# Dropping narrow TensorE products that carry waits, and moving the response ahead of a tile's scores

**Profiler page.** How to read it: one execution, slowest core, us unless ns; L and a number is a source line. 1 busy time by engine, 2 the same in 40 slices (tenths; PEclk the granted TensorE clock), 3 DMA queues, 4 the chain that set the end, 5 groups by cost and what they waited for, 6 DMA issues and landing times.

```text
span 1253.7 us, 22098 instructions
## 1 busy us (share of the span) xinstructions
PE 1143.6 (91%) x7440; PEld 719.8 (57%) x7440; DVE 888.5 (71%) x1802; ACT 586.7 (47%) x1059; POOL 605.7 (48%) x595
## 2 busy tenths in 40 slices
PE   5899576799999999999999999999999999999985
PEld 2455444465666565656565656565656566665553
DVE  6765427495969696969696969696969687877543
ACT  3343042454545455545454545455454636364431
POOL 3213365546474646373737473737464655544110
PEclk9855577899999999999999999999999999999998
DMA  6323302001111212121202020212121212020000
GB/s 222 101 89 101 105 5 93 17 31 48 38 71 38 71 38 71 38 71 38 71 27 82 21 88 21 71 38 71 38 71 38 71 38 71 17 67 18 17 1 33
DMA packets 27607, 70.67 MB, mean 56 GB/s; under 512 B 4725, under 2 KB 11449, under 8 KB 27577
## 3 DMA queue, kind: packets, MB, share of 16 engines
q1 hardware_dynamic: 25528, 68.18, 15.9%
q0 software_dynamic: 2048, 2.10, 0.7%
HBM read 59.78 MB, written 10.49 MB: 56 GB/s over the span
## 4 chain that ended last, share of the span: by engine, by line
PE 61%; DVE 9%; issue 9%; ACT 8%; POOL 1%; DVEq 0%; POOLq 0%; ACTq 0%
PE ps_l L910 10%; PE ps_l L926 9%; PE ps_l L864 7%; ACT kbd L1235 6%; PE ps_s L793 5%; PE ps_l L883 5%; PE ps_l L874 5%; PE ps_l L804 4%; PE ps_o L816 3%; PE ps_l L847 2%; PE ps_l L939 2%; DVE fs L1019 2%; PE ps_l L900 2%; DVE xin L1157 2%; PE ps_s L788 2%
## 5 line engine op out<-in xcount | busy, mean ns | idle before, releaser
L926 PE MATMUL ps_l<-big,w 128*128 128x512 f32 x512 | 231.8, 596 | 0.0
L1360 POOL TENSOR_TENSOR fs<-fs,mx 128x1024 f32<-128x1024 f32 x64 | 127.3, 1989 | 169.2 <-DVE mx L1021 169.2
L1262 ACT ACTIVATE tz<-ps_l,tanh_b 128x512 f32<-128x512 f32 x128 | 88.1, 688 | 161.8 <-DVE big L1109 127.3
L926 PEld LDWEIGHTS ps_l<-big,w 128*128 128x128 f32 x512 | 94.7, 190 | 102.4 <-issue 98.9
L1109 DVE SCALAR_TENSOR_TENSOR big<-tz 128x512 f32<-128x512 f32 x128 | 120.4, 965 | 32.1 <-ACT tz L1263 31.6
L1355 POOL TENSOR_TENSOR fs<-fs,maskneg 128x1024 f32<-128x1024 f32 x64 | 134.0, 2118 | 0.0
L1019 DVE TENSOR_TENSOR fs<-ps_s,fs 128x1024 f32<-128x1024 f32 x64 | 77.8, 1216 | 63.1 <-PE ps_s L793 63.1
L1214 ACT ACTIVATE fs<-fs 128x1024 f32<-128x1024 f32 x64 | 67.7, 1058 | 116.2 <-POOL fs L1360 115.8
L1119 DVE SCALAR_TENSOR_TENSOR yt<-ps_l,cols,yt 128x512 f32<-128x512 f32 x32 | 24.0, 751 | 126.5 <-PE ps_l L926 126.5
L1219 ACT ACTIVATE ptr<-ps_l 128x512 f32<-128x512 f32 x128 | 69.6, 598 | 69.5 <-PE ps_l L804 69.5
L910 PE MATMUL ps_l<-hh,w1h 128*128 128x512 f32 x256 | 87.1, 421 | 3.0 <-DVE yt L1115 1.6
(11 more groups left out here) (223 smaller groups left out, 2336.8 us busy)
## 6 DMA issues: line engine op xcount, KB each, us to landing
fs<-in_fside SPq DMA_DIRECT2D x64, 512.0 KB, 4.2
xin<-in_x SPq DMA_DIRECT2D x32, 512.0 KB, 3.6
out<-xin SPq DMA_DIRECT2D x16, 512.0 KB, 2.6
w<-in_w SPq DMA_DIRECT2D x2, 1024.0 KB, 7.4
gel<-gout SPq DMA_DIRECT2D x16, 128.0 KB, 1.7
gcur<-gel SPq DMA_DIRECT2D x16, 128.0 KB, 2.0
wsel<-in_expert_w,gnow POOLq DMA_INDIRECT x64, 3.0
mask<-in_mask SPq DMA_DIRECT2D x1, 512.0 KB
```

Source lines behind the costliest of these rows:

```text
L926: last = mm(ps[:], w2[:, f, m * P:(m + 1) * P], big[:, f, :], start=(f == first), stop=(f == end - 1))
L1262: fn(tz[:, f % 2, 0, :], rb(f"w1_{f}"), ACT.Tanh, bias=tanh_b1[:, f:f + 1], scale=0.851)
L1360: gp.tensor_tensor(fs[i][:], fs[i][:], mx[:, i, :].unsqueeze(2).to_broadcast([P, H, S]), ALU.subtract).then_inc(*by_pool[i].step(f"sub{i}"))
```

**Old kernel.**

| what | value |
|---|---|
| median of three runs | 1255.4 us (1255.24 to 1255.42) |
| profiled execution, its own time | 1255.49 us |
| its span in the trace | 1253.7 us |
| TensorE (PE) busy | 1143.6 us, 91% |
| VectorE (DVE) busy | 888.5 us, 71% |
| ScalarE (ACT) busy | 586.7 us, 47% |
| GpSimd (POOL) busy | 605.7 us, 48% |
| chain that ended last, share of PE | 61% |
| stretch 640 to 705 us, PE busy of 65 us | 63.46 us, granted clock 1.00 |
| same stretch, DVE, ACT and POOL busy | 50.48, 33.72 and 36.25 us |

**Computes.**

```python
# 1: adapter (expert chosen per sequence), residual, layer norm
hidden = gelu(x @ down_W.T + down_b)
hidden = hidden @ expert_W[idx].T + expert_b[idx] + domain_emb[idx]
x = layernorm(hidden @ up_W.T + up_b + x) * gamma + beta
# 2: conditioned transformer layer, 16 heads of 16
x = ln(x) * (1 + scale) + shift
scores = einsum('bhqd,bhkd->bhqk', q / 4, k) + attention_bias
scores = where(src_mask, -inf, scores)
ctx = softmax(scores) @ v
x = x + (ctx @ Wo + bo)
x = x + gelu2((ln(x) * g2 + beta2) @ W1 + b1) @ W2 + b2
# 3: pairs of features rotated by theta and phi
# 4: gate from the pooled tokens, response of low rank
strength = sigmoid(relu(pooled @ gate_w1.T + b) @ gate_w2.T + b) * sigmoid(safety)
out = x + strength * ((x @ basis) @ basis.T[:, :R] @ resp_w.T + resp_b + safety_bias)
```

**Change tried.** The narrow products go. The waits of a tile's scores are put into a function of their own, `scores_ready`, which is called ahead of an instruction that already stands earlier in the order: the last product of the output projection (for the expert and tile 1), the first context product of the tile two before (tiles 2 and 3), and the response (tile 0 of the next group). The response is moved ahead of tile 0's scores on TensorE, and ahead of tile 0's softmax on VectorE. The expert product moves from bank 2 to bank 3.

```diff
         bank_of = dict(
-            y2r0=0, y2r1=2, wo0=1, wo1=0, ex=2, yr0=1, ...
+            y2r0=0, y2r1=2, wo0=1, wo1=0, ex=3, yr0=1, ...
...
-            def scores(i, s, j):
+            def scores_ready(i, s):
                 if i == 0:
                     pe.wait_ge(front_act.sem, front_act.at("k1", s))
...
                     pe.wait_ge(prev[0].sem, prev[0].at(*prev[1:]))
-                mm(ps_s[:, 0, 0:ST], ident[:], eps[:], start=True, stop=True)
+
+            def scores(i, s):
                 for c in range(KC):
...
             def context(i, s, j):
+                if i in (0, 1):
+                    scores_ready(i + 2, s)
                 if i == 0:
...
-            def expert(s, j):
-                ps = bank("ex", front_dve, "ex", s, j)
+            def expert_ready(s, j):
+                bank("ex", front_dve, "ex", s, j)
                 pe.wait_ge(g_in, (s + 1) * (16 * ST))
                 pe.wait_ge(gel_in, (s + 1) * 16)
-                mm(ps[:, ST * S:ST * S + ST], ident[:], eps[:], start=True, stop=True)
+            def expert(s):
+                ps = rb("ex")
                 for i in T:
...
-            def out_proj(s, j):
+            def out_proj(s, j, front, att):
                 pe.wait_ge(att_dve.sem, att_dve.at("cn1", s))
                 for m in range(KC):
                     ps = bank(f"wo{m}", post_dve, f"wo{m}", s, j)
                     for k in range(KC):
+                        if m == KC - 1 and k == KC - 1:
+                            if front: expert_ready(j + 1, j)
+                            if att: scores_ready(1, j)
                         last = mm(ps[:], wo[:, k, m * P:(m + 1) * P], cu[:, k, :], ...)
...
-                if post: out_proj(p, j)
-                if front: expert(f, j)
-                if att: scores(1, j, j)
+                if post:
+                    out_proj(p, j, front, att)
+                else:
+                    if front: expert_ready(f, j)
+                    if att: scores_ready(1, j)
+                if front: expert(f)
+                if att: scores(1, j)
...
-                if att: context(0, j, j); scores(2, j, j)
+                if att: context(0, j, j); scores(2, j)
...
-                if att: context(1, j, j); scores(3, j, j)
+                if att: context(1, j, j); scores(3, j)
...
                 if post: ff2(1, 0, p, j)
-                if front: scores(0, f, j)
+                if front: scores_ready(0, f)
                 if rear: response(r, j)
+                if front: scores(0, f)
                 if post: ff2(1, 1, p, j)
...
                 if post: ff2b(0, p)                 # VectorE
+                if rear: response(r)
                 if front: softmax(0, f)
-                if rear: response(r)
                 if post: ff2b(1, p)
```

More of the change, by code:

```diff
@@ L704, in build @@
         bank_of = dict(
-            y2r0=0, y2r1=2, wo0=1, wo1=0, ex=2, yr0=1, yr1=2, x2r0=3, x2r1=2, ta0=3, tb0=0, up0=1, up1=0, proj=2,
+            y2r0=0, y2r1=2, wo0=1, wo1=0, ex=3, yr0=1, yr1=2, x2r0=3, x2r1=2, ta0=3, tb0=0, up0=1, up1=0, proj=2,
             ta1=3, tb1=0, hr0=1, hr1=3, g1=0, g2=1, w1_0=3, w1_1=1, w1_2=0, w1_3=1, ta2=3, tb2=2, w1_4=0, w1_5=3,
```

**Predicted.** The prediction took TensorE to bound the loop: 1255.4 us, less 23.2 us for the narrow products removed, plus 4 us for exposed weight loads, gave 1236 us, with a range of 1230 to 1246.

**After the run.**

| what | before | after |
|---|---|---|
| median | 1255.41 us (four runs, 1255.24 to 1256.06) | 1237.04 us (four runs, 1233.98 to 1238.11) |
| profiled execution, its own time | 1255.49 us | 1238.11 us |
| its span in the trace | 1253.7 us | 1236.3 us |
| TensorE instructions x, busy | 7440, 1143.6 us | 7280, 1121.2 us |
| one round of the loop | 64.65 us | 63.46 us |

The account below looks back on a forecast made before the run.

Parts of the forecast that it names:

- TensorE bounds the loop, so the products' time comes off the end: Steady stretch: TensorE busy 63.46 of every 65 us, few waits of 0.27 to 0.5 us, so time removed shortens the kernel.
- A narrow product costs 0.31 us ahead of scores and 0.21 us ahead of the expert product, 23.2 us in all: TensorE's stream: start-to-start steps price 64 removed products at 0.31 us and 16 at 0.21 us, 23.2 us saved.
- Weight loads of the first products will show, at 0.05 us for each of the 80, and cost 4 us: First score product must load its own weights, part of which may show: 0.05 us for each of 80, 4 us back.
- VectorE and ScalarE have slack to follow: Engines beside TensorE: both were claimed to have slack to follow; no size was given.
- The waits that move earlier will nearly all be met: Waits carried by earlier TensorE instructions should nearly all be met; two contexts a round late by 0.3 us would slow it.
- The margin that was worked out: Tile 2's sum on VectorE ends about 767.4, the context product carrying the wait starts 768.83: 1.4 us margin.
- the 1 us feared: About 1 us of the 1.4 us margin goes when TensorE runs ahead, but VectorE moves ahead as well.
- The response ahead of tile 0's scores is free, and the wait of 0.47 us stays: First tile's scores: the response's bank waits for the same key copies, so moving it is free; idle 0.47 us stays.

**Why the prediction was right, and which of its steps was not.**

The main cause of the 18.4 us is that 80 narrow products left the instruction stream of TensorE, which in the main sets the length of a round. In the steady rounds they had cost 1.46 us each round; 1.19 us of it came off the round (64.65 to 63.46 us). With the narrow products put back, but nothing waiting at them, the kernel took 1254.3 us, against 1255.2 us of the kernel before: the earlier place of the waits and the new order of the response, without the removal, are worth about 1 us together by the medians, within the uncertainty. (Its profiled execution, at 1250.4 us the fastest of ten, had rounds of 64.47 us, 0.18 us shorter than before, so a gain of up to 3 us from them is not ruled out.)

- *TensorE bounds the loop, so the products' time comes off the end.* Right in the main: the starts of TensorE's instructions moved together by about the sizes forecast, at the places where the products had stood, and four fifths of it came off the round.
- *A narrow product costs 0.31 us ahead of scores and 0.21 us ahead of the expert product, 23.2 us in all.* Right as TensorE's own time: 1.45 us a round were forecast and 1.46 us were freed. The near equality is partly luck: about 0.15 us a round were lost where an instruction now starts later or takes longer, and about as much was won where expert and score products now stand next to each other.
- *Weight loads of the first products will show, at 0.05 us for each of the 80, and cost 4 us.* Wrong in kind, and right in size by luck; the 0.05 us was taken from no row. Ahead of the scores of tiles 2 and 3 no load shows: from the context product to the instruction behind it the step was 0.58 us with the narrow product there and is 0.58 us with the scores there. At the expert product one may show: it starts 3.60 us after the output projection, where the narrow product had started after 3.51 us, and its weight load starts no earlier than the product itself. But those 0.09 us are already within the 1.46 us freed. What was given back is waiting: 0.32 us a round more for the low part of the projection and 0.12 us more for the keys, less 0.15 us won ahead of the output projection, 0.29 us in all or 4.6 us in 16 rounds.
- *VectorE and ScalarE have slack to follow.* This step failed in part. These are rows of VectorE before the change, the addition of tile 1's scores and the second of its feed-forward products:

```profile
757.94 1.23 DVE L1019 TENSOR_TENSOR fs<-ps_s,fs 128x1024 f32<-128x1024 f32 x1 [0.50 <-PE ps_s L793]
...
775.47 1.69 DVE L1109 SCALAR_TENSOR_TENSOR big<-tz 128x512 f32<-128x512 f32 x1 [0.62 <-ACT tz L1263]
```

and this is the same addition after it:

```profile
747.67 1.23 DVE L1032 TENSOR_TENSOR fs<-ps_s,fs 128x1024 f32<-128x1024 f32 x1
```

VectorE used to sit idle for 0.50 us ahead of this addition, until TensorE had made the scores; after the change the addition starts right behind VectorE's reading of the expert product, and VectorE runs from there to its feed-forward products with one gap of 0.40 us. The second of these products is then held by GpSimd's subtraction of tile 3: it took 1.69 us in the kernel before, 2.00 us after the change, and 0.69 us with the subtraction held back. The low part of the projection follows it, and TensorE waits 0.66 us a round for that part instead of 0.35. Taking this wait away hardly shortens the round: with the subtraction held back it is 63.32 us, and with the low part made first 63.51 us, since a wait for VectorE or for ScalarE takes its place: with the subtraction held back, TensorE won 0.89 us at the low part and lost 0.74 us again further on, at VectorE's normalised tokens. So TensorE no longer sets the round alone.

- *The waits that move earlier will nearly all be met.* Right: after the change TensorE's waits in the steady stretch are those for the low part, for the keys and for a copy by ScalarE, and none is at a context product or at the output projection's last product. The margin that was worked out, from VectorE's sum of tile 2's scores to the context product that carries the wait, shrank less than the 1 us feared: from 1.46 us to 1.14 us.
- *The response ahead of tile 0's scores is free, and the wait of 0.47 us stays.* Nearly: that wait is 0.59 us, and 0.15 us are won ahead of the output projection, where the wait of 0.27 us went; it stays away with the narrow products put back and the response left ahead. With tile 0's part alone put back as it was, the kernel took 1241.5 us, 4.5 us more than with the whole change, about the worth of one narrow product a round.

**What to carry to other kernels.**

Where one engine bounds a loop, price an instruction that only carries waits by the step from its start to the start of the next one: here a product of 4 columns cost 0.21 to 0.31 us, 80 times. Waits that have long been met can ride on work that stands earlier. Then look at how little the other engines still wait for the bounding engine's results: here VectorE's gap of 0.50 us ahead of tile 1's scores was used up, and 0.32 us of the 1.46 us freed in a round came back as a longer wait of TensorE for VectorE.

**What the runs showed of the hardware.**

A feed-forward product on VectorE with both inputs in SBUF took 0.69 us alone (with the subtraction held back) and, after the change, 2.00 us where GpSimd's subtraction had started 0.83 us ahead of it; it ended 0.54 us after the subtraction did. The page "SBUF — State Buffer" of the Trainium skill, section "Who interferes with whom", says that a VectorE instruction with two SBUF inputs contends with a GpSimd instruction that reads SBUF. The trace agrees: 2.00 us beside the subtraction, 0.69 us without it. The low part, with one input in PSUM, took its 0.69 us while the subtraction ran: with the low part made first, the one started at 702.27 us and the other at 702.32.

With no narrow product of the full array between them, products of 64 rows start beside each other: the rows put two score matmuls at 746.35 us, ahead of two expert matmuls at 746.40 us that stand earlier in the program. From the first expert product to the transpositions behind tile 1's scores it was 1.95 us before, and 1.95 us again with the narrow products put back (753.54 to 755.49); after the change it is 1.48 us (745.94 to 747.42). So the narrow product between expert and scores was worth 0.47 us there, where it had been priced at 0.31 us. That the overlap is the reason for the rest is an inference; no run isolates it.
